# Four small multiplications moved later in a selective scan, and the loops of four engines written out

### What does this kernel compute?

```python
def step(h, inp):                       # one time step of the scan
    u_t, dt_t, B_t, C_t = inp
    dA = jnp.exp(dt_t[:, :, None] * A[None])
    h = h * dA + (dt_t * u_t)[:, :, None] * B_t[:, None, :]
    y = jnp.einsum('bdn,bn->bd', h, C_t)
    return (h, y)
...
y = _selective_scan(x, delta, A, Bm, Cm)   # 1024 channels, 16 states, 1024 time steps, batch of 4
y = y + x * D[None, :, None]
y = y * jax.nn.silu(z)
```

### What was edited?

In the scan, the pieces of the next unit's `w` come behind the inputs of states 8, 10, 12 and 14 of the current unit, where they came behind those of states 2, 6, 10 and 14. In the other phases the loops of GpSimd, ScalarE, TensorE and VectorE are written out: the same body is emitted once for each turn, with constants where the register was. SyncE keeps its loops.

```diff
-GATE_AT, WEIGH_AT, WEIGH_EVERY = 2, 2, 4
+GATE_AT, WEIGH_AT, WEIGH_EVERY = 2, 8, 2
...
-            with pool.Fori(0, B - 1) as b:
+            for b in range(0, B - 1):
                 turn(b, False)
...
-            with act.Fori(0, CHUNKS // 2 - 1) as pair:
+            for pair in range(0, CHUNKS // 2 - 1):
                 turn(pair)
...
-            with pe.Fori(1, B) as b:
+            for b in range(1, B):
                 turn(b)
...
-            with dve.Fori(1, PAIRS // TURN) as q:
+            for q in range(1, PAIRS // TURN):
                 turn(q)
```

More of the change, by code:

```diff
@@ L360, in _ @@
             negate_max(0, 0, -1)
-            with act.Fori(0, B - 1) as b:
+            for b in range(0, B - 1):
                 turn(b, False)
@@ L493, in _ @@
             turn_max(0, 0, -1)
-            with pe.Fori(0, B - 1) as b:
+            for b in range(0, B - 1):
                 turn(b, False)
@@ L563, in _ @@
             join_max(0, -2)
-            with dve.Fori(0, B - 1) as b:
+            for b in range(0, B - 1):
                 turn(b, False)
@@ L658, in _ @@
                                pattern=[[-1, P]], channel_multiplier=1).then_inc(const_made, 1)
-            with pool.Fori(0, CHUNKS // 2) as pair:
+            for pair in range(0, CHUNKS // 2):
                 c = 2 * pair
@@ L778, in _ @@
             pe.wait_ge(quantized, 4)
-            with pe.Fori(0, CHUNKS // 2 - 1) as pair:
+            for pair in range(0, CHUNKS // 2 - 1):
                 turn(pair)
@@ L851, in _ @@
             quantize(2)
-            with dve.Fori(0, CHUNKS // 2 - 1) as pair:
+            for pair in range(0, CHUNKS // 2 - 1):
                 turn(pair)
@@ L1122, in _ @@
             turn(0, first=True)
-            with act.Fori(1, B) as b:
+            for b in range(1, B):
                 turn(b)
@@ L1268, in _ @@
             turn(0, first=True)
-            with dve.Fori(1, B) as b:
+            for b in range(1, B):
                 turn(b)
@@ L1797, in _ @@
             turn(0, first=True)
-            with act.Fori(1, B - 1) as b:
+            for b in range(1, B - 1):
                 turn(b)
@@ L2039, in _ @@
             act.wait_ge(const_made, 4)
-            with act.Fori(0, PAIRS // TURN) as q:
+            for q in range(0, PAIRS // TURN):
                 for s in range(TURN):
@@ L2099, in _ @@
             turn(0, first=True)
-            with pool.Fori(1, PAIRS // TURN - 1) as q:
+            for q in range(1, PAIRS // TURN - 1):
                 turn(q)
@@ L2111, in _ @@
             pe.transpose(row_b[:], sel[:].rearrange("e g c -> e (g c)"), ident[0:EXPERTS, 0:EXPERTS]).then_inc(rows_turned, 1)
-            with pe.Fori(0, PAIRS // TURN) as q:
+            for q in range(0, PAIRS // TURN):
                 def turn(s):
```

### What did one profiled run look like?

One profiled execution on the slowest core, in us unless ns is written; L12 is line 12 of the kernel. 1 busy time (PEld: TensorE's weight loads), 2 busy tenths in 40 slices (PEclk: granted clock), 3 DMA queues, 4 the chain that ended last, 5 costly groups with the idle time before them and its releaser, 6 DMA issues. The chain is left out here.

```text
span 5003.8 us, 62615 instructions
## 1 busy us (share of the span) xinstructions
PE 3999.9 (80%) x21463; PEld 2609.4 (52%) x21463; DVE 2873.5 (57%) x4125; ACT 2269.1 (45%) x4056; POOL 2060.3 (41%) x1028
## 2 busy tenths in 40 slices
PE   8999999999869997999964776777677769794661
PEld 3444444444357775655643655665566547583220
DVE  2553554535442223477877877887688869485115
ACT  1332323323232222254454876887688869331120
POOL 4331323303012221022226867886788769430231
PEclk8999999999989998999986988999899989896786
DMA  3111221211120002122214112022110110465997
GB/s 110 58 41 56 69 85 43 52 59 52 44 93 18 34 34 85 70 98 96 93 70 144 51 66 87 35 68 76 60 68 35 68 68 10 154 234 175 283 306 240
DMA packets 186765, 448.35 MB, mean 90 GB/s; under 512 B 18208, under 2 KB 19872, under 8 KB 185984
## 3 DMA queue, kind: packets, MB, share of 16 engines
q1 hardware_dynamic: 164016, 376.33, 22.3%
q0 software_dynamic: 18256, 60.19, 4.2%
q10 hardware_dynamic: 4224, 8.39, 0.4%
HBM read 266.31 MB, written 127.94 MB: 79 GB/s over the span
## 5 line engine op out<-in xcount | busy, mean ns | idle before, releaser
L1417 POOL TENSOR_TENSOR sc_hb<-sc_w,sc_b_all 128x2048 f32<-128x2048 f32 x256 | 1154.6, 4546 | 18.2 <-DMA sc_b_all<-bc_d 15.7
L1489 PE MATMUL sc_turn<-sc_ident,sc_hb 128*128 128x128 f32 x4096 | 671.1, 288 | 417.5 <-ACT sc_h_T L1441 202.6
L1451 ACT ACTIVATE sc_decay<-sc_dt,sc_a_neg 128x512 f32<-128x512 f32 x1024 | 802.6, 784 | 338.3 <-DVE sc_hb L1556 334.0
L1441 ACT ACTIVATE sc_h_T<-sc_turn,sc_c_col 128x512 f32<-128x512 f32 x1024 | 793.6, 775 | 20.2 <-PE sc_turn L1489 17.7
L1489 PEld LDWEIGHTS sc_turn<-sc_ident,sc_hb 128*128 128x128 f32 x4096 | 453.0, 144 | 640.9 <-ACT sc_h_T L1441 365.1
L1556 DVE TENSOR_TENSOR_SCAN sc_hb<-sc_decay,sc_hb 128x512 f32<-128x512 f32 x512 | 604.9, 1216 | 174.3 <-POOL sc_hb L1417 159.2
L1556 DVE TENSOR_TENSOR_SCAN sc_hb<-sc_decay,sc_state,sc_hb 128x512 f32<-128x512 f32 x512 | 613.9, 1265 | 154.0 <-POOL sc_hb L1417 146.5
L1495 PE MATMUL sc_y_acc<-sc_ident,sc_h_T 128*128 128x128 f32 x4096 | 617.5, 279 | 0.0
L1495 PEld LDWEIGHTS sc_y_acc<-sc_ident,sc_h_T 128*128 128x128 f32 x4096 | 496.7, 145 | 0.1
L340 ACT ACTIVATE at_probs<-at_sc_T 128x512 f32<-128x512 f32 (+3 forms) x768 | 319.0, 503 | 272.9 <-PE at_sc_T L430 223.1
L517 DVE TENSOR_REDUCE at_part_max<-at_misc 128x1 f32<-128x512 f32 (+3 forms) x512 | 287.8, 587 | 107.8 <-PE at_misc L399 52.1
(11 more groups left out here) (258 smaller groups left out, 7078.2 us busy)
## 6 DMA issues: line engine op xcount, KB each, us to landing
ex_w<-in_w SPq DMA_DIRECT2D x32, 1536.0 KB, 9.8
sc_b_all<-bc_d SPq DMA_DIRECT2D x32, 1024.0 KB, 12.2
ex_w<-in_w SPq DMA_DIRECT2D x32, 768.0 KB, 14.9
at_q_st<-at_high SPq DMA_DIRECT2D x128, 128.0 KB, 3.4
sz_d<-fr_sz SPq DMA_DIRECT2D x64, 256.0 KB, 2.0
xs_d<-fr_xs SPq DMA_DIRECT2D x64, 256.0 KB, 2.0
dt_d<-fr_soft SPq DMA_DIRECT2D x64, 256.0 KB, 2.1
sc_dt<-dt_d SPq DMA_DIRECT2D x16, 1024.0 KB, 5.1
```

What stands on the lines that cost most here:

```text
L1417: pool.tensor_tensor(hb[:, n % STATE_SLOTS], w[:, i % 2], b_all[:, i // 2, n].unsqueeze(1).broadcast_to([P, GROUP, CHUNK]), ALU.mult)\
L1441: act.activation(h_T[:, (n * BLOCKS + k) % TURN_SLOTS], turn_b[k % 2][:], ACT.Copy, scale=c_col[:, i // 2, k, n:n + 1]).then_inc(h_T_done, 1)
L1451: act.activation(decay[c % 2][:], dt[:, i % 2, c], ACT.Exp, scale=a_neg[:, i % 2 * GROUP + c, n:n + 1]).then_inc(decay_done, 1)
L1489: last = pe.transpose(turn_b[k % 2][:, c], hb[:, n % STATE_SLOTS, c, k * P:(k + 1) * P], ident[:])
```

### How fast was the old version?

| | |
|---|---|
| median of 3 runs | 5001.35 us (4990.62 to 5009.61) |
| the profiled execution, its own time | 5005.33 us |
| its span in the trace | 5003.8 us, 62615 instructions |
| busy PE, DVE, ACT, POOL | 3999.9, 2873.5, 2269.1, 2060.3 us |
| GpSimd's state inputs (L1417) | 256 of 4546 ns, 1154.6 us |
| GpSimd's `w` pieces (L1407) | 60 of 1277 ns, 76.6 us |
| instruction queues q8 and q14 | 2.47 and 0.97 MB |

### What happened to the run time?

Change in run time: -6.3%.

| | before | after |
|---|---|---|
| median | 5003.16 us (4990.62 to 5009.61, 4 runs) | 4686.12 us (4678.07 to 4694.56, 4 runs) |
| ratio, with its 95% interval | | 0.9369 [0.9344, 0.9394] |
| span of the profiled execution | 5003.8 us | 4692.8 us |
| instructions | 62615 | 58072 |

The medians are 317 us apart. From here on the scan is measured from the start of VectorE's first recurrence to that of its last; in the kernel before that is from 2690.7 to 4263.5 us of the span, so the last one starts later than the 4256 us given for it above.

A forecast was written before the change was run, and what follows sets the result against it. The prediction took the late load to set the scan's pace once in each unit, with VectorE the bound after the change. 5001 us less 295 for the scan and 15 for the loops gave 4691, predicted as 4690 us, range 4645 to 4725.

The forecast's parts named there:

- The mechanism of the scan: Scan: the late load stalls GpSimd once a unit and VectorE waits for it; pieces behind state 8 remove the stall.
- The estimate of when GpSimd comes to its first piece: Scan, changed kernel: with four slots GpSimd ends input 8 at about 20 us after the gating, the load having landed.
- Its lead over VectorE there: Scan, GpSimd at state 8: a lead estimated at 3.7 us, of which four pieces eat 3.2 us in all.
- One reading of the trace: Scan before the change: GpSimd idle for 23.86 us of the 15.2 us between the gating's end and the inputs' landing.
- The term for the scan: Scan: 300 of VectorE's 305.8 us of waits for GpSimd go, less some 5 us; 295 us off.
- new small waits: Scan, after the pieces move: some 5 us of waits that were to appear, set against the 300 us taken off.
- The term for the loops: Written-out loops outside the scan: 15 us off, from TensorE's 23.2 us of waits on ScalarE's queue in 8 places.
- The sum: Whole kernel: 5001 - 295 - 15 = 4691 us.

### Why was the prediction right, and which terms were off?

The prediction was 4690 us, the measured median is 4686.12 us. The mechanism of the scan was right. Its size was put too low, the gain from the loops did not come, and the two errors nearly cancel, so that part of the closeness is luck.

**The main cause.** GpSimd made the next unit's product `w = dt * xs` in four small pieces, the first one behind state 2. But the buffers of `dt` and `xs` come free only after VectorE has gated the older unit's output, in that same state 2, and the output has been stored; the new data was in place 15.2 us after the gating. GpSimd, which works in order, stood still for it once in a unit, 341.5 us in 15 places, and VectorE, which sets the pace of the scan, waited 305.8 us for GpSimd's state inputs. With the first piece behind state 8, GpSimd comes to it 19.7 us after the gating, with the data in place after 16.2 us. With only the places of the pieces changed the kernel took 4675.3 us for 5003.04 us (ratio 0.9352 [0.9337, 0.9368]), the scan shrank from 1572.8 to 1246.7 us, and VectorE's idle time before its recurrences from 328.3 to 11.4 us.

**It is the place of the first piece, by its distance to the load.** With the pieces behind states 4, 7, 10 and 13 the kernel took 4863.64 us and GpSimd's idle time on the load was 205.5 us, as worked out from the 15.2 us beforehand (one run). With the spacing of two states but the first piece still behind state 2 it took 5008.32 us, with 347.1 us idle (one run).

**The estimate of when GpSimd comes to its first piece** was about 20 us after the gating, from the limit of four slots; 19.7 us were measured. Its lead over VectorE there was put at 3.7 us, and the four pieces were to eat 3.2 us of it. In the changed kernel's second unit the lead is 3.6 us at input 8 and 0.5 us at input 15. It carried all four pieces, with little to spare.

**One reading of the trace was off.** The prediction said that GpSimd sat idle for 23.86 us of the 15.2 us between the end of the gating and the landing. Its idle time began at 2806.07 - 23.86 = 2782.21 us, 8.6 us before the gating ended, since GpSimd was that far ahead. No term of the sum hung on it.

**The term for the scan was mis-sized.** It was put at 295 us: 300 of the 305.8 us, less 5 us of new small waits. Measured were 324.8 us. VectorE's waits for GpSimd fell by 299.4 us, as forecast, and the new small waits did not come: the 6.4 us that are left stand ahead of the scan's first recurrence. The idle time before the recurrences fell by 315.1 us, since VectorE's waits for ScalarE's decay also went from 16.1 to 2.0 us. Those waits were taken for a separate matter, but part of them follows the stall. Here is the restart of the kernel before, VectorE's timeline:

```profile
2811.81 1.22 DVE L1556 TENSOR_TENSOR_SCAN sc_hb<-sc_decay,sc_hb 128x512 f32<-128x512 f32 x1 [20.96 <-POOL sc_hb L1417]
...
2818.16 1.22 DVE L1556 TENSOR_TENSOR_SCAN sc_hb<-sc_decay,sc_hb 128x512 f32<-128x512 f32 x1 [0.55 <-ACT sc_decay L1451]
2820.72 2.53 DVE L1556 TENSOR_TENSOR_SCAN sc_hb<-sc_decay,sc_hb 128x512 f32<-128x512 f32 x2 [1.34 <-ACT sc_decay L1451]
```

After 20.96 us of stall come two more waits, 0.55 and 1.34 us, for ScalarE, which was itself behind TensorE's turned blocks (over the scan it waited for them 16.6 us in 23 places before, 1.2 us in 3 places after). Of the other 9.7 us, 6.5 us are the busy time of the 1024 recurrences, 1218.8 us before and 1212.3 us after. One recurrence did not get faster (its mean is 1265 or 1216 ns before, 1264 or 1217 ns after): the busy time counts the stretch in which one ends and the next begins only once. That fewer waits leave more of them overlapping is our reading and was not tested.

**The term for the loops was wrong.** Written-out loops were put at a gain of 15 us, read from 23.2 us that TensorE waited in eight places on ScalarE's queue in the front phase. With the loops written out alone the kernel took 5010.55 us against 5003.04 us, ratio 1.0012 [1.0002, 1.0023]: no gain, and a loss of 1 to 12 us. The changed kernel, against the one with only the pieces moved, says the same: 4686.12 us and 4675.3 us, 10.8 us apart. The 23.2 us had next to nothing to do with the loops: in the changed kernel the same wait is still 22.8 us. It comes once in each of eight chunks, where ScalarE's queue hands on buffers for which VectorE has to be done first. 62615 instructions became 58072. Of those that the profile counts as busy work only ScalarE's fell in number, by 16, all of them of the kind ACT_TABLE_LOAD, and 15 of these in the expert phase. There TensorE's wait for ScalarE fell by 12.4 us, while its wait for the transfer of the gathered tokens, 53.1 to 61.0 us in four executions with loops, was 69.6 and 82.0 us in two without. That fits a transfer that comes last there whatever ScalarE does; it was not tested by itself. The instruction queues moved 3.66 MB in place of 3.44 MB.

The page "Runtime: NRT & Kernel Launch" of the Trainium skill, section "Instruction fetch mechanics", says that a taken branch out of the window that has been fetched forces a stall, and calls that one reason to unroll fully where possible. By that rule the written-out loops should have gained. The kernel with the loops alone written out shows no gain. It has about 20 turns an engine, each of tens to hundreds of microseconds; what was saved on them, if anything, was less than what was lost.

**The sum.** By the kernels with one part each, the pieces brought 327.7 us where 295 us were forecast, and the loops cost 7.5 us in one comparison and 10.8 us in the other where a gain of 15 us was forecast. That is some 30 us too little and 22 to 26 us too much, so the sum came out closer than its terms.

**What stays open.** Where the loss of the written-out loops sits is not known. The expert phase, 342.6 us before and 354.8 us in the changed kernel's profile, is not evidence for it: with the loops written out alone it took 338.7 us, and in the kernels with loops 332.5 to 342.6 us. First pieces behind other states than 2, 4 and 8 were not tried, so nothing here shows which place is the best.

### What carries over to other kernels?

When an engine works in order and feeds the one that sets the pace, place work that hangs on a late transfer by the clock and not by symmetry: take from the trace when the data lands after the event that frees its buffer, take how far the engine may run ahead, and put the first such piece behind the point where both have passed. Check then that the engine still has a lead when it gets there: with a lead of 3.6 us four pieces of 1.27 us cost nothing, and left 0.5 us of it; without a lead each made the next engine wait. Before writing loops out for speed, look for a wait that ends at a loop's turn, and for what stands behind it: here the turns of one phase held 12.4 us of such waits, TensorE then waited longer for a transfer, and the phase was no shorter.

### What did the runs show of the hardware?

TensorE's granted clock fell in the stalls: it averaged 0.62, 0.62, 0.64 and 0.58 in four of them, and 0.55, 0.53, 0.68 and 0.75 in the 7 us after each. The stretches of the kernel before around the first of these, with busy time and count of PE, PEld, DVE, ACT and POOL, then granted clock, DMA share and GB/s:

```profile
2770.00:2790.00 20.00, 17.47 (x115) 12.62 (x115) 19.90 (x23) 19.32 (x33) 12.20 (x3) 1.00 0.00 1
2790.00:2813.00 23.00, 1.88 (x7) 0.74 (x6) 2.04 (x4) 1.30 (x2) 6.93 (x3) 0.62 0.50 182
2813.00:2820.00 7.00, 6.86 (x36) 6.86 (x37) 5.83 (x8) 4.92 (x8) 7.00 (x2) 0.55 0.01 2
2822.00:2842.00 20.00, 18.71 (x148) 15.73 (x146) 19.63 (x21) 19.89 (x34) 20.00 (x6) 1.00 0.00 1
```

The clock is at its upper level, 2.4 GHz, before the stall, near the lower one, 1.2 GHz (0.55 on average), in the 7 us after TensorE has begun again, and at the upper one after that. Four turned blocks take 1.06 us in the slow stretch and 0.60 us behind it:

```profile
2818.32 1.06 PE L1489 MATMUL sc_turn<-sc_ident,sc_hb 128*128 128x128 f32 x4
...
2820.09 0.60 PE L1489 MATMUL sc_turn<-sc_ident,sc_hb 128*128 128x128 f32 x4
```

So a stall may cost a little more than its length. Over the whole scan the granted clock was 0.90 before and 0.99 in the changed kernel; that TensorE at the lower level is what held ScalarE and VectorE back after each stall is read from the order of these rows and was not tested by itself.

The expert phase varied between 332.5 and 354.8 us in six executions, with its mean transfer rate at 275 and 257 GB/s in the shortest and the longest; a difference of 10 us there says nothing in a single profile.

A hardware loop can hold instructions that its written-out form does not need: with loops ScalarE ran two ACT_TABLE_LOAD in each of the expert phase's eight turns, of 1.283 us each, and one in all with the loops written out.
